# Masked dynamic depthwise convolution: four repeated tile loads moved in among the next batch's passes

**Profile.** How to read it: one execution, slowest core, us unless ns; L and a number is a source line. 1 busy time by engine, 2 the same in 40 slices (tenths; PEclk the granted TensorE clock), 3 DMA queues, 4 the chain that set the end, 5 groups by cost and what they waited for, 6 DMA issues and landing times.

```text
span 1241.4 us, 8265 instructions
## 1 busy us (share of the span) xinstructions
PE 991.9 (80%) x2634; PEld 469.7 (38%) x2634; DVE 899.8 (72%) x740; ACT 864.0 (70%) x852; POOL 184.7 (15%) x93
## 2 busy tenths in 40 slices
PE   0003999897788899889688889898949989999995
PEld 0003543443333444434233354343424335445442
DVE  0000888895778788788478788887848787999986
ACT  6888778732666678764367577885427667999995
POOL 0000100000000000000000000000000002998885
PEclk9999999999799999999889989999989999999998
DMA  9999999999999999999999999999999996999998
GB/s 397 422 422 420 375 407 427 426 427 426 427 426 427 413 371 426 426 428 425 426 427 427 426 409 386 426 427 426 427 425 428 425 427 267 418 424 423 420 422 372
DMA packets 70698, 514.56 MB, mean 415 GB/s; under 512 B 7936, under 2 KB 8704, under 8 KB 9088
## 3 DMA queue, kind: packets, MB, share of 16 engines
q1 hardware_dynamic: 42864, 312.71, 60.8%
q10 hardware_dynamic: 27792, 201.34, 38.5%
HBM read 312.69 MB, written 201.33 MB: 414 GB/s over the span
## 4 chain that ended last, share of the span: by engine, by line
DMA 66%; ACT 13%; PE 8%; DVE 7%; issue 3%; SPq 1%; ACTq 1%; POOL 0%; DVEq 0%; POOLq 0%
DMA out_dram<-outs 33%; DMA slots<-x_dram 29%; PE tile_ps L692 8%; ACT outs L563 6%; DVE outs L857 5%; DMA out_dram<-slots 5%; ACT slots L517 3%; ACT tile_ps L575 2%; DVE outs L879 2%; ACT outs L562 1%; SPq L423 1%; ACT outs L583 0%; ACTq L528 0%; ACT slots L583 0%; DVE slots L860 0%
## 5 line engine op out<-in xcount | busy, mean ns | idle before, releaser
L692 PE MATMUL tile_ps<-slots,mats 128*128 128x510 f32 (+3 forms) x1894 | 816.8, 588 | 107.7 <-DVE outs L879 106.2
L857 DVE SCALAR_TENSOR_TENSOR outs<-slots,taps,outs 128x1020 f32<-128x1020 f32 (+1 forms) x432 | 553.8, 1282 | 179.9 <-ACT outs L563 169.2
L692 PEld LDWEIGHTS tile_ps<-slots,mats 128*128 128x128 f32 x1894 | 360.0, 193 | 557.2 <-issue 550.6
L517 ACT ACTIVATE slots<-slots 128x2048 f32<-128x2048 f32 x184 | 349.8, 1902 | 95.0 <-DMA slots<-x_dram 94.9
L563 ACT ACTIVATE outs<-slots,weights_sb,taps 128x2040 f32<-128x2040 f32 x144 | 298.8, 2075 | 0.0
L562 ACT ACTIVATE outs<-weights_sb 128x8 f32<-128x8 f32 x144 | 30.7, 213 | 237.9 <-DMA out_dram<-outs 226.4
L879 DVE TENSOR_TENSOR outs<-outs,tile_ps 128x1024 f32<-128x1024 f32 x144 | 174.9, 1215 | 9.5 <-PE tile_ps L692 8.8
L466 POOL TENSOR_SCALAR_AFFINE_SELECT mats<-taps 128x128 f32<-128x128 f32 x27 | 18.3, 699 | 915.6 <-PE tile_ps L692 548.0
L692 PE MATMUL tile_ps<-slots 128*128 128x510 f32 (+3 forms) x328 | 116.0, 502 | 8.4 <-ACT outs L583 5.0
L692 PE MATMUL tile_ps<-weights_sb 128*48 128x144 f32 x164 | 26.3, 315 | 113.9 <-ACT tile_ps L514 111.1
L857 DVE SCALAR_TENSOR_TENSOR tile_ps<-slots,taps,tile_ps 128x1530 f32<-128x1530 f32 (+2 forms) x49 | 87.7, 1789 | 4.6 <-ACT tile_ps L575 4.5
(11 more groups left out here) (50 smaller groups left out, 153.9 us busy)
## 6 DMA issues: line engine op xcount, KB each, us to landing
slots<-x_dram SPq DMA_DIRECT2D x283, 1024.0 KB, 19.9
out_dram<-outs ACTq DMA_DIRECT2D x169, 1024.0 KB, 9.3
out_dram<-slots ACTq DMA_DIRECT2D x22, 1024.0 KB, 16.0
slots<-x_dram SPq DMA_DIRECT2D x7, 2048.0 KB, 28.4
out_dram<-slots ACTq DMA_DIRECT2D x2, 512.0 KB, 7.9
halo<-x_dram SPq DMA_DIRECT2D x12, 64.0 KB, 20.8
weights_sb<-weights_dram SPq DMA_DIRECT2D x1, 461.5 KB, 24.5
```

The source lines that it names most:

```text
L517: act.activation(x_t, x_t, ACT.Copy, accum_out=to).then_inc(pooled, 1)
L692: return nc.tensor.matmul(out_ap, lhsT, rhs, start=start, stop=stop)
L857: return V.scalar_tensor_tensor(o, xr, tap(n, k), o, ALU.mult, ALU.add)
```

**Starting point.**

- time, median of 3 runs: 1242.94 us (1237.26 to 1242.99)
- profiled execution, its time / span: 1243.09 us / 1241.4 us
- busy share: PE, DVE, ACT, POOL: 80%, 72%, 70%, 15%
- DMA: bytes, mean rate: 514.56 MB, 415 GB/s
- chain that ended last: DMA, ACT, PE, DVE: 66%, 13%, 8%, 7%
- ACT's waits for loads to be averaged / for stores ahead of a start: 94.9 us / 226.4 us
- median load, issue to landing: 19.9 us

**Computes.**

```python
B, C, H, W = 4, 192, 256, 256            # float32
pooled = x.mean(axis=(2, 3))
t = pooled @ w1.T
t = gamma * (t - running_mean) * rsqrt(running_var + EPS) + beta
t = relu(t)
wt = (t @ w2.T + b2).reshape(b * DIM, 1, 3, 3) * MASK   # row above (3 taps) and left (1 tap) + bias
...
out = conv_general_dilated(x, wt, padding=((1, 1), (1, 1)), feature_group_count=b * DIM) + bias
```

**Change tried.** The repeated tiles 7 to 10 of the list (tiles 28 to 31 of the batch) are taken out of the run that follows the last pass and put in at positions 6, 9, 12 and 15 of the list, so that two passes stand between each two. With LEAD = 3, position 6 is just ahead of pass 9. This holds for batches 0 to 2; passes behind them come later in the list, and from about tile 22 of each batch on both lists are the same. The averages that ACT makes of the passes move with them.

```diff
+AMONG = (7, 8, 9, 10)
...
     for b in range(B - 1):
         todo = [("pass", b + 1, m) for m in range(LEAD, TPB - keep_of(b + 1))]
-        todo += [("again", b, j) for j in range(OTHERS - MIXED) if KEEP + j != HELD]
+
+        for k, j in enumerate(AMONG):
+            todo.insert(PASS + 3 * k, ("again", b, j))
+        todo += [("again", b, j) for j in range(OTHERS - MIXED) if KEEP + j != HELD and j not in AMONG]
```

**Estimate beforehand.** The prediction took the kernel as bound by its DMA engines at 426 GB/s. A loss of 3 to 6 us over three batches, less about half given back, made 1242.9 + 2.5 = 1245.4 us; it predicted 1245.5 us, range 1237 to 1253.

**Outcome.** New time over old: 1.0069, so slower.

| | before | after |
|---|---|---|
| time, median (runs) | 1241.63 us (10; 1236.49 to 1243.1) | 1251.3 us (10; 1245.77 to 1253.42) |
| ratio to before, 95% interval | | 1.0069 (1.0054 to 1.0084) |
| profiled execution, time / span | 1243.09 / 1241.4 us | 1245.77 / 1244.0 us |
| DMA: bytes, mean rate | 514.56 MB, 415 GB/s | 514.56 MB, 414 GB/s |
| busy share: PE, DVE, ACT, POOL | 80, 72, 70, 15% | 80, 72, 70, 15% |

The change costs 0.69% by the ratio, some 9 us.

A forecast was written before the change was run, and what follows sets the result against it.

The forecast's parts named there:

- The bound: Mid-batch, DMA engines busy throughout at 426 GB/s; no bytes removed, so only time below that rate can change.
- The wait: After each batch turn, SP sits about 9 us until tile 4 frees a place, with passes 7 and 8 alone under way.
- Where the loss falls, and its size: During SP's wait 0.3 to 0.9 MB is not moved, 1 to 2 us; after it the queue is full again.
- The sum: Over three batches 3 to 6 us lost, less about half given back: 1242.9 + 2.5 = 1245.4 us.
- The part given back: At the turns, tile 4 is quicker because its store has less competition, returning about half of the 3 to 6 us.
- The later averages: Later waits for pooling, some two tiles later than now, fall under a busy DMA; no cost added.
- The strongest way to the other side: Ten places in turn instead of six fill later turns' slow stretches: about 3 us a turn at two turns, 1236 us.
- the likeliest of its three outcomes: Whole kernel's time: within 0.5% had chance 0.54, faster by over 0.5% 0.2, slower by over 0.5% 0.26.

The follow-up runs named there:

- second trace: The changed kernel run once more with no edit, against the kernel before: 1250.24 us against 1242.69, ratio 1.0062 (1.0039 to 1.0085); its profiled execution took 1249.55 us.

**Why the prediction was right on the cause and too low on its size.**

**The cause of the measured outcome.** The changed kernel is 0.69% slower (interval 0.54 to 0.84%) because SP, which issues all loads in one fixed order, now stands at a wait for tile 4 of the running batch just after each turn of batches, when only the last few passes are under way; the DMA engines, which bound the kernel, then run below full rate: in the ten microseconds behind the three waits at 332, 340 and 336 GB/s, where the kernel before ran at 426, 426 and 425. With that one wait a batch added to the kernel before, ahead of pass 9, and nothing moved, the kernel took 1252.34 us against 1244.14 (ratio 1.0077, 1.0056 to 1.0098). With the first of the four moved tiles put back and the other three left at the places in the list that the change gave them, it took 1241.84 us against 1244.14 (0.9997, 0.9979 to 1.0014). In that last kernel SP stood even longer, 12.8 us at one wait of the second turn, but with three more passes already sent, and the engines stayed at 426 GB/s. So the wait ahead of pass 9 is enough for the loss, and without it none that can be measured is left.

**The bound: right.** The prediction said that the kernel is bound by the DMA engines, which move the same bytes after the change, so that only stretches below 426 GB/s can gain or lose. Between the three turns both kernels run at 426 to 427 GB/s. Over the three turns the kernel before lost 14.0 us against that rate and the changed one, in its second trace, 19.4: 5.4 us more, where that execution took 6.5 us more.

**The wait: right.** The prediction foresaw SP standing for about 9 us at tile 4's wait. The longest wait in the trace of the changed kernel is 9.9 us at each of the three turns; at the second, SP issues no load between 453.92 and 464.91 us. One reading was off by one load: the pass numbered 9 went out at 455.76 us in the kernel before, and the load at 456.77 us was the next one, which changes the 9 us by a few tenths. The Trainium skill says, in "DMA: Bandwidth & Descriptors", section "Anatomy of one DMA — SWDGE (gpsimd) path", that the DMA engines themselves don't wait on semaphores and that every such wait is served on the issuing sequencer before dispatch. The trace agrees for these loads of SP: what stands behind the wait in SP's order is held too. Pass 9 went out at 465.88 us instead of 455.76, and the added wait alone cost 0.77%.

**Where the loss falls, and its size: the step that failed.** The sum took 0.3 to 0.9 MB that is not moved during the wait, 1 to 2 us a turn, and held that the queue is full again as soon as three loads go out at its end. For the most part it was the other way round: the larger loss came behind the wait. In the changed kernel SP stood from 150.15 to 160.09, 453.92 to 464.91 and 761.15 to 771.10 us. The ten microseconds of the wait and the ten behind it, at each turn, first in the kernel before, then in the changed kernel (the last figure is GB/s):

```profile
150.00:160.00 10.00, 10.00 (x25) 4.52 (x24) 9.69 (x9) 9.68 (x11) 0.00 (x0) 1.00 1.01 358
160.00:170.00 10.00, 10.00 (x24) 4.38 (x24) 8.40 (x8) 7.03 (x10) 0.00 (x0) 1.00 1.01 426
455.00:465.00 10.00, 10.00 (x25) 4.38 (x24) 8.18 (x8) 6.46 (x7) 0.00 (x0) 1.00 1.02 431
465.00:475.00 10.00, 10.00 (x25) 4.52 (x24) 9.06 (x8) 10.00 (x12) 0.00 (x0) 1.00 1.01 426
761.00:771.00 10.00, 10.00 (x25) 4.40 (x24) 7.43 (x7) 7.55 (x9) 0.00 (x0) 1.00 1.01 427
771.00:781.00 10.00, 10.00 (x25) 4.41 (x24) 8.86 (x8) 8.60 (x10) 0.00 (x0) 1.00 1.01 425
```

```profile
150.00:160.00 10.00, 10.00 (x25) 4.51 (x24) 8.82 (x8) 7.56 (x7) 0.00 (x0) 1.00 0.73 299
160.00:170.00 10.00, 10.00 (x25) 4.42 (x24) 9.04 (x9) 8.47 (x10) 0.00 (x0) 1.00 0.98 332
455.00:465.00 10.00, 10.00 (x25) 4.37 (x24) 7.67 (x7) 6.63 (x8) 0.00 (x0) 1.00 1.01 425
465.00:475.00 10.00, 8.77 (x22) 3.77 (x21) 7.41 (x6) 9.31 (x9) 0.00 (x0) 1.00 0.94 340
761.00:771.00 10.00, 10.00 (x25) 4.51 (x24) 7.57 (x7) 7.13 (x11) 0.00 (x0) 1.00 1.01 428
771.00:781.00 10.00, 10.00 (x25) 4.42 (x24) 8.10 (x7) 7.75 (x8) 0.00 (x0) 1.00 0.95 336
```

At 426 GB/s as full rate, the waits themselves cost 1.4 us more than before at the first turn and nothing at the other two, where the loads and stores under way kept the engines busy almost to the end. The stretches behind them cost 2.2, 2.0 and 2.1 us, against nothing before: a term that the sum had put at nothing. The second trace of the changed kernel has 320, 424 and 427 GB/s during the waits and 330, 322 and 315 behind them.

At the second turn the queue ran dry just as the wait ended, 213 GB/s from 465 to 467 us, and the six microseconds after it ran at 356. Three tile loads did go out within two microseconds, but then SP stood again, for tile 5, until 471.75 us. That second stand is not what the loss needs: with the wait ahead of pass 9 alone, six tile loads went out from 465.06 to 469.93 us, and 465 to 473 us still ran at 297 GB/s. The Trainium skill, "DMA: Bandwidth & Descriptors", section "Bandwidth", gives 341 GB/s for a transfer of 1 MB and 425 for one of 16 MB, measured on loads issued from GpSimd. Ten microseconds at 341 would lose 2.0 us, an estimate from that page. The trace's 332 to 340 GB/s behind the waits is close to it, but here several transfers were under way at a time, so this is no proof that the cause is the same.

**The part given back: wrong.** Half of the loss was taken off because tile 4 would be done sooner with fewer loads beside the stores. From the end of tile 0 to the end of tile 4 the changed kernel took 21.5, 25.6 and 24.5 us at the three turns, against 22.5, 24.1 and 24.9 before: 71.6 us against 71.5 together, so nothing was given back in this way. Without that term the forecast's own sum was 3 to 6 us; the measured loss is 8.6 us (0.69%), about 3 us a turn. The forecast of 1245.5 us was thus 5.8 us under the measured 1251.3, which was still inside its range of 1237 to 1253, and the likeliest of its three outcomes, within 0.5%, was not the one that came.

**The later averages: right.** It held that averages some two tiles later fall under busy DMA engines. Moved alone, by one to three tiles, they gave a ratio of 1.001 (0.9994 to 1.0027).

**The strongest way to the other side.** Ten places in turn instead of six were to fill the dips at the turns, for 1236 us. With all four tiles four places later in the list the ratio was 0.9986 (0.9971 to 1.0). With the last three of them among the passes it was 0.9997 (0.9979 to 1.0014). In one trace of each the turns lost 11.0 and 10.6 us at 426 GB/s, against 14.0 in the kernel before, so the dips may have filled a little; but a gain from the interleaving itself is at most 0.3% of the time, and neither interval excludes that there is none.

**What to carry to other kernels.**

When loads are issued in one fixed order, a load put forward in the list brings its wait along and holds everything behind it: place it where its slot is already free in the trace of the kernel before, four places later here. Look at how much is under way when the issuer stops: a wait of 12.8 us with three more loads out cost nothing that could be measured, one of 9.9 us without them about 3 us. And after a queue has run low, count the refill too, not only the gap.

**What the runs showed of the hardware.**

After the queue had run low the DMA engines did not go back to 426 GB/s with the first loads: over 467 to 473 us their busy share was 0.98 but the rate 356 GB/s, where 1.01 and 425 stood in the kernel before. The kernel before has such a stretch too, 155 to 160 us, with a share of 1.00 at 307 GB/s. A busy share near 1 doesn't mean full rate; the GB/s column has to be read beside it:

```profile
467.00:473.00 6.00, 4.77 (x12) 2.01 (x11) 5.11 (x5) 6.00 (x7) 0.00 (x0) 1.00 0.98 356
```

What sets the lower rate was not separated.
